# Expert tiles fetched and scattered by index per tile, and log(1+e) taken directly in the first mixer phase

## The chip, the cores and the metric

The program runs on one core of a Trainium2 chip. The metric is the device time of one execution in microseconds, and the number to predict is the median over several executions of the changed kernel. Everything is float32 except one mask in bfloat16.

## The reference, cut to what matters

A vision tower of two layers works on 64 images, which give 64 x 37 = 2368 tokens of width 192. Layer 0 is a patch embedding, a selective-scan mixer and an expert layer; layer 1 is a two-direction mixer and a small decision tree. Two places matter here. The first is the softplus inside the first mixer:

```python
delta, B, C = jnp.split(x_dbl, [DT_RANK, DT_RANK + N_STATES], axis=-1)
delta = jax.nn.softplus(delta @ W_dt + b_dt)
```

The second is the expert layer of layer 0: a router gives 8 logits for a token, the two largest experts are taken, their weights are the softmax of the two logits, and the output is the weighted sum of both experts' results, where an expert is `down(silu(gate(z)) * up(z))` with a hidden width of 768. Then layer 1 goes on with the token states plus this sum.

## The kernel before

The token states stay in SBUF as `h_all`, 96 partitions x 2 halves x 2368 tokens. They are cut into 8 chunks of 296 tokens (8 images); for row work a chunk is 4 groups of 74 tokens. The phases follow each other, and each ends when all engines have come to its end:

- `ratio_phase` is the patch embedding and the first mixer, in 8 units of one chunk each. The softplus is max(x,0) + log(1+e) with e = exp(-|x|). ScalarE writes |x| (L1338), max(x,0) (L1340) and e (L1342), then 1+e into the PSUM tile `a_ps` (L1345), and `logs` takes its logarithm (L1359). As 1+e was rounded, VectorE repairs this in `f_soft` with two instructions (L1512, L1514). GpSimd adds the result to max(x,0) (L1037), and VectorE's scan of suffix sums (L1521) waits for that. `f_soft` stands in VectorE's fixed order at state 12 of 16. At the start of the phase SP also writes 4.2 MB of zeros into `z_slots` (L1000).
- `scatter_stage` (L1650) routes. VectorE runs a chain of some 35 small instructions on [74, 32 x 8] tiles. TensorE counts, and the chain ends with `slots` (L1811), which holds for each token and each of its two experts a row in a list of 44 tiles x 128 slots, sorted by expert. Meanwhile the normalized states `z` are loaded from `z_scratch` (L1709), turned to token rows by TensorE (L1846), copied by ScalarE (L1825), and written into their slots by GpSimd with indirect DMAs (L1742): one for 74 tokens and one expert, so 64 in all. The expert weights, 24 loads of 576 KB, are issued by SP in between (L1713).
- `tile_stage` (L1863) works through the 44 tiles. SP loads tile k+2 from `z_slots` by a plain DMA (L1908) once TensorE has turned tile k, and stores results into `y_slots` (L1912). TensorE's order in tile k is: gate and up for the first half (L1961), turn of the next tile's rows `z_t(k+1)` (L1951), turn of the second hidden half of tile k-1 (L1970), gate and up for the second half, the product with the down weights of tile k-1 (L1978), turn of the first hidden half. VectorE's `y_c(k-1)` (L2043) copies the result of tile k-1 out of PSUM at the end of tile k.
- `gather_stage` (L2080) reads the two result rows of each token by 64 indirect DMAs from GpSimd (L2114), multiplies by the softmax weights (L2127), adds both (L2130), turns them back (L2144) and adds them to `h_all` (L2133).
- `mix_phase` is the second mixer, and `tree_phase` the tree. The change leaves both as they are.

Engines run their own instruction orders, written out by hand, and wait on semaphores. GpSimd's queue is in order too: an instruction that waits holds back all behind it.

Of the kernel before, what the change touches and what calls it, by code (L numbers as in the profile page):

```python
# [816 lines left out]
def ratio_phase(nc, t, h_all, logits_all, ident, mean_w, eps_ln, one):  # L817
    LOGITS = EXPERTS
    UNITS = CHUNKS
    with ExitStack() as ctx:  # L820
# [15 lines left out]
        zero_row = sb("zero_row", [SLOTS, D], F32)  # L836
        ln_one = sb("ln_one", [128, 1], F32)
# [61 lines left out]
        s_soft = sem("s_soft")  # L899
# [62 lines left out]
        def _(sp):  # L962
# [61 lines left out]
        def _(pool):  # L1024
# [9 lines left out]
            def f_dx(f):  # L1034
                pool.wait_ge(s_soft, f * 2 + 2)
# [56 lines left out]
        def _(pe):  # L1092
# [112 lines left out]
            class Run:  # L1205
                def front(self, f):
# [23 lines left out]
                    pe.wait_ge(s_soft, 2)  # L1230
                    f_var(2)

                def main(self, x, tail, front):
                    for s in range(STATES):
# [31 lines left out]
                        if s == 11 and tail is not None:  # L1266
                            if front is not None:
                                pe.wait_ge(s_soft, front * 2 + 2)
# [3 lines left out]
                        if s == 12:  # L1272
                            if tail is not None:
                                t_mean(tail)
                            elif front is not None:
                                pe.wait_ge(s_soft, front * 2 + 2)
# [24 lines left out]
        def _(act):  # L1301
# [6 lines left out]
            a(ln_one[:, :], one[:, :], ACT.Ln).then_inc(s_seta, 1)  # L1308
# [26 lines left out]
            def f_abs(f):  # L1335
# [7 lines left out]
                act.wait_ge(s_args, f * 2 * J + 2 * J)  # L1343
                act.wait_ge(s_log1p, f * 3 + 1)
                a(ps_3, flat(ex[:, :, :]), ACT.Identity, bias=one[:, :]).then_inc(s_log1p, 1)  # L1345
# [9 lines left out]
            def logs(f, norms):  # L1355
                use_set("natural_log_exp_and_others")
                if f is not None:
                    act.wait_ge(s_log1p, f * 3 + 2)
                    a(lnx[:, :], ps_3, ACT.Ln).then_inc(s_log1p, 1)  # L1359
# [90 lines left out]
        def _(dve):  # L1450
# [16 lines left out]
            v_.tensor_scalar(half_id[:, :], ident[:, :], 0.5, None, ALU.mult).then_inc(s_seta, 1)  # L1467
            dve.wait_ge(s_seta, 4)
            v_.tensor_scalar(half_a[:, :], b.a[:, :], -0.5, None, ALU.mult).then_inc(s_seta, 1)
            dve.wait_ge(s_seta, 5)  # L1470
# [38 lines left out]

            def f_soft(f):  # L1510
                dve.wait_ge(s_log1p, f * 3 + 3)
                v_.scalar_tensor_tensor(ps_3, ps_3, -1.0, flat(ex[:, :, :]), ALU.add, ALU.subtract).then_inc(s_soft, 1)  # L1512
                dve.wait_ge(s_soft, f * 2 + 1)
                v_.scalar_tensor_tensor(lnx[:, :], lnx[:, :], ln_one[:, :], ps_3, ALU.subtract, ALU.subtract).then_inc(s_soft, 1)  # L1514
# [44 lines left out]
            class Run:  # L1559
                def front(self, f):  # L1560
# [14 lines left out]
                    f_soft(f)  # L1575
# [3 lines left out]
                def main(self, x, tail, front):  # L1579
                    for s in range(STATES):  # L1580
# [4 lines left out]
                        if s == 12 and front is not None:  # L1585
                            f_soft(front)
# [36 lines left out]
def expert_phase(nc, t, h_all, route_all, ident):  # L1623

    with ExitStack() as ctx:
# [3 lines left out]
        def sem(name):  # L1633
            return ctx.enter_context(nc.semaphore(f"b_{name}"))

        share = [sb(f"share{i}", [TP, GROUPS], F32) for i in range(2)]
        slots = sb("slots", [TP, GROUPS * 2], U32)
        tile_expert = sb("tile_expert", [1, TILES], I32)
        with (
            nc.sbuf_tensor("b_w_gate", [DP, EXPERTS, DH, HID], F32) as w_gate,  # L1640
            nc.sbuf_tensor("b_w_up", [DP, EXPERTS, DH, HID], F32) as w_up,
            nc.sbuf_tensor("b_w_down", [128, EXPERTS, HK, D], F32) as w_down,
        ):
            s_w = sem("s_w")
            scatter_stage(nc, t, route_all, ident, share, slots, tile_expert, w_gate, w_up, w_down, s_w)
            tile_stage(nc, t, ident, tile_expert, w_gate, w_up, w_down, s_w)
        gather_stage(nc, t, h_all, ident, share, slots)


def scatter_stage(nc, t, route_all, ident, share, slots, tile_expert, w_gate, w_up, w_down, s_w):  # L1650

    with ExitStack() as ctx:
# [20 lines left out]
        steps_t = sb("steps", [TP, TILES], F32)  # L1673
# [13 lines left out]
        idx = [sb(f"idx{i}", [TP, TG * 2], U32) for i in range(2)]  # L1687
        ps_zt = [pb(f"ps_zt{i}", [128, 2, BANK], F32) for i in range(2)]
        ps_rank = pb("ps_rank", [128, BANK], F32)
        ps_tot = pb("ps_tot", [128, BANK], F32)  # L1690

# [8 lines left out]
        s_idx = sem("s_idx")  # L1700
        s_issue = sem("s_issue")
        s_scat = [sem(f"s_scat{i}") for i in range(2)]
        block = ctx.enter_context(nc.Block())
        SCAT = 16 * TG * 2

        @block.sync
        def _(sp):
            def load_z(c, i):
                sp.dma_start(zc[i][:, :, :], t["z_scratch"][:, :, bass.ds(c * CT, CT)]).then_inc(s_zc[i], 16)  # L1709

            def load_w(e):
# [3 lines left out]
            load_z(0, 0)  # L1715
            load_z(1, 1)
            sp.dma_start(below[:, :], t["below"]).then_inc(s_const, 16)
            sp.dma_start(steps_t[:, :], t["steps"]).then_inc(s_const, 16)
            for c in range(CHUNKS):
                load_w(c)  # L1720
                if c + 2 < CHUNKS:
                    sp.wait_ge(s_tr, c + 1)
                    load_z(c + 2, c % 2)

        @block.gpsimd
        def _(pool):
# [4 lines left out]
            pool.wait_ge(s_r, SLOT_STEPS)  # L1731

            def chunk(c, half, i):
                since(pool, s_scat[i], half * SCAT)
                g.tensor_copy(idx[i][:, :], slots[:, bass.ds(c * TG * 2, TG * 2)]).then_inc(s_idx, 1)
                pool.wait_ge(s_idx, c + 1)
# [649 lines left out]
```

## Time and profile before

| what | value |
|---|---|
| median of 3 runs (lowest, highest) | 2411.02 us (2408.59, 2417.02) |
| profiled execution: its own time, its span | 2409.96 us, 2407.9 us |
| PE, PEld busy | 1760.5 us (73%), 1109.3 us (46%) |
| DVE, ACT, POOL busy | 1533.3 us (64%), 1164.1 us (48%), 1491.8 us (62%) |
| mean granted TensorE clock | 0.839 |
| first mixer phase with the embedding | 0 to about 778 us |
| scatter stage | about 778 to 919 us |
| tile stage | about 919 to 1276 us |
| gather stage | about 1276 to 1404 us |
| second mixer and tree | 1404 to 2408 us |

PE is TensorE's matmul part and PEld its weight load, DVE is VectorE, ACT is ScalarE, POOL is GpSimd, SP is SyncE, which only issues DMAs. A line of the timeline says when an instruction or a run of like instructions began, how long it took, and in brackets how long the engine was idle before it and what released it. The bound moves from stage to stage, so the whole-span shares say little; each stage is read for the wait that ends last in it.

### The profile page before, as it was taken

What the parts mean: (1) busy time and instruction counts of PE and PEld (TensorE: products, weight loads), DVE (VectorE), ACT (ScalarE), POOL (GpSimd) and SP (SyncE); (2) the same over time, 40 slices, a digit from 0 to 9 for tenths busy, and PEclk for the clock granted to TensorE, in tenths of its full rate; (3) what the DMA queues carried; (4) which work ended last, traced back from release to release, by engine and by line L of the source; (5) the groups of instructions that cost most, each with busy time, mean ns of one, the idle gap of its engine ahead of it and who ended that gap; (6) DMA issues with size and microseconds to landing.
All of it is one profiled execution on the core that took longest, in us unless ns stands there. A gap on an engine that the chain in (4) does not pass through costs nothing. (4 is left out here: it accounts for less than half of the span.)

```text
span 2407.9 us, 22591 instructions
## 1 busy us (share of the span) xinstructions
PE 1760.5 (73%) x6372; PEld 1109.3 (46%) x6373; DVE 1533.3 (64%) x1477; ACT 1164.1 (48%) x2482; POOL 1491.8 (62%) x783
## 2 busy tenths in 40 slices
PE   6677766766856107999992037988989899989876
PEld 4444434433423104777771025555555555555533
DVE  1278777877786101233231224999999999898994
ACT  0388768677764001111110005766666666666640
POOL 0377767677774671000005725999999998999990
PEclk9779878877877558999996557989999999999986
DMA  3412021111210920000001112322223222222201
GB/s 133 168 51 80 33 79 58 56 65 51 85 34 24 242 68 25 25 26 23 26 22 28 32 46 85 111 86 97 81 87 106 81 81 81 81 87 99 103 36 31
DMA packets 74581, 169.35 MB, mean 70 GB/s; under 512 B 21627, under 2 KB 43260, under 8 KB 74524
## 3 DMA queue, kind: packets, MB, share of 16 engines
q1 hardware_dynamic: 58140, 161.12, 20.4%
q0 software_dynamic: 16384, 7.55, 1.6%
q8 instruction: 26, 0.43, 0.1%
q14 instruction: 31, 0.25, 0.0%
HBM read 151.53 MB, written 16.83 MB: 70 GB/s over the span
## 5 line engine op out<-in xcount | busy, mean ns | idle before, releaser
L379 POOL TENSOR_TENSOR c_val<-c_dx,c_rows 128x888 f32<-128x888 f32 x256 | 538.8, 2133 | 3.3 <-POOL c_dx L369 3.0
L451 PE MATMUL c_ps_y<-c_val,ident 128*128 128x444 f32 x1024 | 427.0, 564 | 22.3 <-DVE c_val L761 20.1
L756 DVE TENSOR_TENSOR_SCAN c_dec<-c_dec,c_val 128x888 f32<-128x888 f32 x192 | 385.0, 2005 | 57.1 <-ACT c_dec L678 49.1
L1530 DVE TENSOR_TENSOR_SCAN a_dec<-a_dec,a_val 128x888 f32<-128x888 f32 x128 | 257.4, 2011 | 88.4 <-ACT a_dec L1375 79.3
L451 PEld LDWEIGHTS c_ps_y<-c_val,ident 128*128 128x128 f32 x1024 | 200.6, 200 | 207.4 <-issue 162.2
L1050 POOL TENSOR_TENSOR a_val<-a_dx,a_rows 128x888 f32<-128x888 f32 x128 | 263.6, 2068 | 34.7 <-PE a_ps_y L1113 34.1
L1113 PE MATMUL a_ps_y<-a_val,a_half_id 128*128 128x444 f32 x512 | 245.2, 625 | 52.8 <-DVE a_val L1542 37.0
L2032 DVE TENSOR_TENSOR e_hid<-e_act_g,e_ps_gu 128x384 f32<-128x384 f32 x88 | 48.8, 554 | 332.7 <-ACT e_act_g L2014 330.2
L1055 POOL TENSOR_TENSOR a_val<-a_val,a_rows 128x888 f32<-128x888 f32 x80 | 177.4, 2217 | 125.8 <-DVE a_val L1537 124.3
L1375 ACT ACTIVATE a_dec<-a_delta,a_m_a 128x288 f32<-128x288 f32 x384 | 172.0, 490 | 146.0 <-DVE a_dec L1454 144.4
L2108 POOL COPY g_idx<-b_slots 74x8 uint32 (+1 forms) x8 | 1.6, 204 | 366.3 <-ACTq L2082 366.3
L384 POOL TENSOR_TENSOR c_val<-c_val,c_rows 128x888 f32<-128x888 f32 x64 | 182.9, 2857 | 61.8 <-DVE c_val L756 59.8
L1387 ACT ACTIVATE a_ratio<-a_suffix,a_shift,a_half_a 128x296 f32<-128x296 f32 x384 | 212.9, 620 | 0.0
L761 DVE TENSOR_TENSOR c_val<-c_dec,c_rows 128x888 f32<-128x888 f32 x192 | 207.8, 1082 | 6.6
L1113 PEld LDWEIGHTS a_ps_y<-a_val,a_half_id 128*128 128x128 f32 x512 | 110.6, 221 | 164.5 <-issue 85.2
L2014 ACT ACTIVATE e_act_g<-e_ps_gu 128x384 f32<-128x384 f32 x88 | 43.2, 491 | 294.3 <-PE e_ps_gu L1961 294.3
L756 DVE TENSOR_TENSOR_SCAN c_val<-c_side,c_val 128x888 f32<-128x888 f32 x64 | 170.2, 2699 | 0.0
L1961 PE MATMUL e_ps_gu<-b_w_gate,e_zxt 96*128 x352 | 129.6, 490 | 0.6 <-ACT e_zxt L2009 0.6
L1961 PE MATMUL e_ps_gu<-b_w_up,e_zxt 96*128 x352 | 129.1, 490 | 0.0
L678 ACT ACTIVATE c_dec<-c_delta,c_mf_a 128x288 f32<-128x288 f32 x288 | 128.4, 487 | 0.0
L678 ACT ACTIVATE c_dec<-c_delta,c_mb_a 128x288 f32<-128x288 f32 x288 | 128.3, 487 | 0.0
L675 ACT ACTIVATE c_dec<-c_zeros 128x24 f32<-128x24 f32 x192 | 36.3, 189 | 172.8 <-DVE c_val L761 165.3
(258 smaller groups left out, 3090.1 us busy)
## 6 DMA issues: line engine op xcount, KB each, us to landing
c_rows<-rows SPq DMA_DIRECT2D x128, 592.0 KB, 5.0
a_rows<-rows SPq DMA_DIRECT2D x64, 592.0 KB, 4.0
a_ratio<-in_x SPq DMA_DIRECT2D x8, 864.0 KB, 4.5
b_w_gate<-in_w_gate SPq DMA_DIRECT2D x8, 576.0 KB, 11.2
b_w_up<-in_w_up SPq DMA_DIRECT2D x8, 576.0 KB, 12.6
b_w_down<-in_w_down SPq DMA_DIRECT2D x8, 576.0 KB, 14.0
z_slots<-a_zero_row SPq DMA_DIRECT2D x1, 4224.0 KB, 22.7
e_zx<-z_slots SPq DMA_DIRECT2D x44, 96.0 KB, 1.9
```

The source lines that it names most:

```text
L379: g.tensor_tensor(val[n % VALS][:, :, :], dx[x.buf][:, :, :], row(n, 0), ALU.mult).then_inc(s_val, 1)
L384: g.tensor_tensor(v, v, row(n, 1), ALU.mult).then_inc(s_cpool, 1)
L451: m = mm(ps_y[:, h, 0:YB], ident[:, :], v[:, h * YB:(h + 1) * YB], start=lead, stop=last)
L678: m = a(d[:, j * CI:(j + 1) * CI, rest], imgs(delta[x.buf][:, j, :])[:, :, rest], ACT.Exp, scale=x.b.a[:, at:at + 1])
L756: v_.tensor_tensor_scan(out, d, v, 0.0, ALU.mult, ALU.add).then_inc(s_scan, 1)
L761: v_.tensor_tensor(val[n % VALS][:, :, :], h, row(n, 1), ALU.mult).then_inc(s_cdir, 1)
L1050: g.tensor_tensor(val[n % VALS][:, :, :], dx[:, :, :], row(n, 0), ALU.mult).then_inc(s_val, 1)
L1055: g.tensor_tensor(v, v, row(n, 1), ALU.mult).then_inc(s_cpool, 1)
L1113: m = mm(ps_y[:, h, 0:YB], half_id[:, :], v[:, h * YB:(h + 1) * YB], start=lead, stop=last)
L1387: m = a(imgs(r[:, j * CT:(j + 1) * CT]), suffix[x % 2][:, j, :, 1:SEQ1], ACT.Tanh, scale=half_a[:, at:at + 1], bias=shift[:, :])
L1530: v_.tensor_tensor_scan(d, d, flat(val[n % VALS][:, :, :]), 0.0, ALU.mult, ALU.add).then_inc(s_scan, 1)
L1961: m = mm(ps_gu[h][:, g_, 0:HH], zxt[i][:, kk, :], w[:, bass.ds(e, 1), kk, h * HH:(h + 1) * HH].rearrange("p a n -> p (a n)"), start=(kk == ...
```

## The change

Two parts are changed. In the first mixer phase, ScalarE's 1+e into PSUM and VectorE's two repair instructions go; ScalarE takes the logarithm of e with a bias of one in one instruction, and GpSimd adds it directly. TensorE, which had waited for the repair before it used `ps` again, waits for max(x,0) instead.

In the expert part the rows are no longer scattered token by token. The routing stage (`route_stage`) writes `z` in token order into `z_rows`, by plain DMAs issued from ScalarE's queue, 74 partitions each; SP issues all weight loads at once. VectorE builds comparison tiles in 8 parts and TensorE multiplies them (64 products, summed in `ps_map`), which gives for each slot of each tile the token (`source`), the output row (`target`) and the softmax weight (`weight`). The tile stage then fetches the 128 rows of a tile by one indirect DMA and spreads its 128 result rows by another, both from GpSimd, and VectorE multiplies by the weight as it copies the result out. The gather stage reads both rows of each token with 8 plain DMAs of 74 partitions and only adds. The 4.2 MB of zeros become one row.

```diff
@@ ratio_phase
-                a(ps_3, flat(ex[:, :, :]), ACT.Identity, bias=one[:, :]).then_inc(s_log1p, 1)
...
-                    a(lnx[:, :], ps_3, ACT.Ln).then_inc(s_log1p, 1)
+                    a(lnx[:, :], flat(ex[:, :, :]), ACT.Ln, bias=one[:, :]).then_inc(s_log1p, 1)
...
-                        if s == 12 and front is not None:
-                            f_soft(front)
@@ route_stage, SP
+            for tile, name in ((below, "below"), (steps_t, "steps"), (codes, "codes"), (spare, "spare")):
+                sp.dma_start(tile[...], t[name]).then_inc(s_const, 16)
+            for e in range(EXPERTS):
+                for tile, dram in ((w_gate, t["w_gate"]), (w_up, t["w_up"]), (w_down, t["w_down"])):
                     sp.dma_start(tile[:, e, :, :], dram[e]).then_inc(s_w, 16)
@@ route_stage, VectorE
+            for i in range(PARTS):
+                if i > 1:
+                    dve.wait_ge(s_map, i - 1)
+                of = is_tile[i % 2]
+                step(tt(of[:, :, 0:TILES], spread(tile_f, i, TILES), steps_b(TILES), ALU.is_equal))
+                step(tt(of[:, :, TILES:], of[:, :, 0:TILES], spread(share_of, i, TILES), ALU.mult))
+                step(tt(of[:, :, 0:TILES], of[:, :, 0:TILES], spread(code_of, i, TILES), ALU.mult))
+                tt(is_row[i % 2][:, :, :], spread(row_f, i, SLOTS), steps_b(SLOTS), ALU.is_equal).then_inc(s_hot, 1)
@@ route_stage, ScalarE
+            def rows(c):
                 act.wait_ge(s_tr, c + 1)
+                if c > 1:
+                    act.wait_ge(s_zr[c % 2], c // 2 * 16)
+                a(zt[c % 2][:, :, :].rearrange("p (b q) d -> p b (q d)", b=2), ps_zt[c % 2][0:TP, :, 0:TG // 2 * D],
                   ACT.Copy).then_inc(s_zt, 1)
+                if c + 2 < CHUNKS:
+                    load_z(c + 2)
+                act.wait_ge(s_zt, c + 1)
+                act.dma_start(t["z_rows"][c * CT:(c + 1) * CT, :].rearrange("(q p) d -> p q d", p=TP),
+                              zt[c % 2][:, :, :]).then_inc(s_zr[c % 2], 16)
@@ route_stage, TensorE
+            for i in range(PARTS):
+                place(i)
+                if i % 2 == 0 and 4 + i // 2 < CHUNKS:
+                    rows(4 + i // 2)
@@ tile_stage
+        @block.gpsimd
+        def _(pool):
+            def fetch(k):
+                if k > 1:
+                    pool.wait_ge(s_z, k - 1)
+                pool.indirect_dma_start(zx[k % 2][:, :], None, t["z_rows"],
+                                        bass.IndirectOffsetOnAxis(source[:, k:k + 1], 0)).then_inc(s_x[k % 2], 16)
+
+            def spread(k):
+                pool.wait_ge(s_yc, k + 1)
+                pool.indirect_dma_start(t["y_rows"], bass.IndirectOffsetOnAxis(target[:, k:k + 1], 0),
+                                        y[k % 2][:, :], None).then_inc(s_st[k % 2], 16)
+
+            fetch(0)
+            fetch(1)
+            for k in range(TILES):
+                if k + 2 < TILES:
+                    fetch(k + 2)
+                spread(k)
...
-                v_.tensor_copy(y[i][:, :], ps_y[:, 0:D]).then_inc(s_yc, 1)
+                v_.tensor_scalar(y[i][:, :], ps_y[:, 0:D], weight[:, bass.ds(k, 1)], None, ALU.mult).then_inc(s_yc, 1)
@@ gather_stage
+            for c in range(CHUNKS):
+                if c >= GOT:
+                    sp.wait_ge(s_mix, c - GOT + 1)
+                sp.dma_start(got[c % GOT][:, :, :, :],
+                             t["y_rows"][2 * c * CT:2 * (c + 1) * CT, :].rearrange("(q p k) d -> p q k d", p=TP, k=2)
+                             ).then_inc(s_got[c % GOT], 16)
```

## Rows read from the trace of the kernel before

**Rows 1.** Stages: us, busy PE, PEld, DVE, ACT, POOL (x instructions), clock, DMA share, GB/s.

```profile
777.80:919.50 141.70, 13.68 (x68) 10.22 (x68) 13.04 (x36) 6.57 (x9) 89.08 (x81) 0.50 0.59 141
919.50:1276.50 357.00, 355.08 (x1584) 255.56 (x1584) 105.75 (x220) 56.35 (x133) 0.00 (x0) 0.99 0.08 24
1276.50:1404.00 127.50, 9.75 (x64) 7.78 (x64) 28.36 (x32) 0.00 (x0) 91.83 (x72) 0.52 0.15 30
```

**Rows 2.** Timeline of one unit of the first mixer phase: start, us, engine, line, [idle <- releaser].

```profile
400.36 1.00 ACT L1345 ACTIVATE a_ps<-a_ex,one 128x888 f32<-128x888 f32 x1
...
410.76 2.02 DVE L1530 TENSOR_TENSOR_SCAN a_dec<-a_dec,a_val 128x888 f32<-128x888 f32 x1 [4.75 <-ACT a_dec L1375]
...
413.96 1.06 DVE L1512 SCALAR_TENSOR_TENSOR a_ps<-a_ps,a_ex 128x888 f32<-128x888 f32 x1
...
415.06 1.14 DVE L1514 SCALAR_TENSOR_TENSOR a_lnx<-a_lnx,a_ln_one,a_ps 128x888 f32<-128x888 f32 x1
...
419.40 1.92 POOL L1037 TENSOR_TENSOR a_delta<-a_delta,a_lnx 128x888 f32<-128x888 f32 x1
```

**Rows 3.** Timeline of the scatter stage, all engines.

```profile
792.81 0.51 DVE L1814 TENSOR_TENSOR s_past<-s_steps,s_ends 1x352 f32<-1x352 f32 x1
...
806.34 1.35 POOL L1742 DMA_INDIRECT z_slots<-s_zt,s_idx  x1 [0.30 <-issue]
...
808.88 1.36 POOL L1742 DMA_INDIRECT z_slots<-s_zt,s_idx  x1 [0.99 <-POOL s_idx L1735]
...
817.36 0.81 ACT L1825 ACTIVATE s_zt<-s_ps_zt 74x768 f32<-74x768 f32 x1 [32.31 <-DMA z_slots<-s_zt,s_idx]
...
818.30 1.49 PE L1846 MATMUL s_ps_zt<-ident,s_zc 96*74 96x96 f32 x8 [18.78 <-ACT s_zt L1825]
...
910.98 1.35 POOL L1742 DMA_INDIRECT z_slots<-s_zt,s_idx  x1 [0.30 <-issue]
...
919.58 0.63 PE L1951 MATMUL e_ps_z<-ident,e_zx 128*96 128x128 f32 x2 [58.21 <-DMA e_zx<-z_slots]
```

**Rows 4.** Timeline of the gather stage.

```profile
1291.48 1.35 POOL L2114 DMA_INDIRECT g_got<-y_slots,g_idx  x1 [0.30 <-issue]
...
1295.96 1.82 DVE L2127 TENSOR_TENSOR g_got<-g_got,b_share 74x768 f32<-74x768 f32 x2 [19.48 <-DMA g_got<-y_slots,g_idx]
...
1394.00 1.35 POOL L2114 DMA_INDIRECT g_got<-y_slots,g_idx  x1 [0.30 <-issue]
...
1398.81 1.82 DVE L2127 TENSOR_TENSOR g_got<-g_got,b_share 74x768 f32<-74x768 f32 x2 [9.62 <-DMA g_got<-y_slots,g_idx]
```

**Rows 5.** Short stretches around the first z and weight loads, columns as in rows 1.

```profile
780.00:780.30 0.30, 0.00 (x0) 0.00 (x0) 0.30 (x1) 0.00 (x0) 0.00 (x0) 0.50 1.10 351
...
781.40:781.50 0.10, 0.10 (x2) 0.10 (x3) 0.10 (x1) 0.00 (x0) 0.00 (x0) 0.50 0.21 36
...
795.00:805.00 10.00, 1.47 (x8) 1.16 (x8) 0.00 (x0) 0.00 (x0) 8.17 (x7) 0.50 1.04 276
```

**Rows 6.** DMA issues of the page: count, KB each, median us to landing.

```profile
e_zx<-z_slots SPq DMA_DIRECT2D x44, 96.0 KB, 1.9
```

**Rows 7.** Timeline of one tile of the tile stage.

```profile
945.03 0.36 DVE L2043 COPY e_y<-e_ps_y 128x192 f32<-128x192 f32 x1 [0.98 <-PE e_ps_y L1978]
...
947.64 0.39 PE L1951 MATMUL e_ps_z<-ident,e_zx 128*96 128x128 f32 x2
...
953.02 0.36 DVE L2043 COPY e_y<-e_ps_y 128x192 f32<-128x192 f32 x1 [0.97 <-PE e_ps_y L1978]
```

**Rows 8.** PE in the first mixer phase around an idle time of 2.55 us.

```profile
470.63 1.66 PE L1113 MATMUL a_ps_y<-a_val,a_half_id 128*128 128x444 f32 x4
...
474.83 2.94 PE L1113 MATMUL a_ps_y<-a_val,a_half_id 128*128 128x444 f32 x4 [2.55 <-DVE a_val L1542]
```

**Rows 9.** PE alone in two stretches of the tile stage: busy, granted clock, DMA.

```profile
919.50:925.50 6.00, 5.36 (x10) 0.50 0.06 16
...
944.60:952.60 8.00, 8.00 (x38) 1.00 0.08 25
```

More of the change, by code:

```diff
@@ L1631, in sb @@
             return ctx.enter_context(nc.sbuf_tensor(f"b_{name}", shape, dt))
[L1633 to L1637, printed above, removed]
         tile_expert = sb("tile_expert", [1, TILES], I32)
+        source = sb("source", [SLOTS, TILES], U32)
+        target = sb("target", [SLOTS, TILES], U32)
+        weight = sb("weight", [SLOTS, TILES], F32)
         with (
@@ L1690, in scatter_stage @@
         ps_tot = pb("ps_tot", [128, BANK], F32)
+        ps_map = pb("ps_map", [128, BANK], F32)
         s_const = sem("s_const")
@@ L1845, in rows, with place @@
                         at = (q % 2) * D + m_ * DP
-                        m = nc.tensor.transpose(ps_zt[i][0:TP, q // 2, at:at + DP], zc[i][:, m_, q * TP:(q + 1) * TP],
+                        m = nc.tensor.transpose(ps_zt[c % 2][0:TP, q // 2, at:at + DP], zc[c % 2][:, m_, q * TP:(q + 1) * TP],
                                                 ident[0:DP, 0:DP])
                 m.then_inc(s_tr, 1)
-            rows(0, 0, 0)
-            rows(1, 0, 1)
-            pe.wait_ge(s_const, 32)
+            def place(i):
+                pe.wait_ge(s_hot, i + 1)
+                for n in range(PART):
+                    m = mm(ps_map[:, 0:2 * TILES], is_row[i % 2][:, n, :], is_tile[i % 2][:, n, :],
+                           start=(i == 0 and n == 0), stop=(i == PARTS - 1 and n == PART - 1))
+                m.then_inc(s_map, 1)
+            rows(0)
+            rows(1)
+            pe.wait_ge(s_const, 64)
             pe.wait_ge(s_r, HIT_STEPS)
@@ L2121, in _ @@
             v_ = nc.vector
-            def chunk(c, half, i):
-                dve.wait_ge(s_got[i], half * GOT + GOT)
-                for k in range(2):
-                    w = share[k][:, bass.ds(c * TG, TG)].unsqueeze(2).broadcast_to([TP, TG, D])
-                    v_.tensor_tensor(got[i][k][:, :, :], got[i][k][:, :, :], w, ALU.mult).then_inc(s_scaled, 1)
-                dve.wait_ge(s_scaled, c * 2 + 2)
-                since(dve, s_mt, c - 1)
-                v_.tensor_tensor(mix[i][:, :, :], got[i][0][:, :, :], got[i][1][:, :, :], ALU.add).then_inc(s_mix, 1)
-                dve.wait_ge(s_mt, c + 1)
-                here = h_all[:, :, bass.ds(c * CT, CT)]
-                v_.tensor_tensor(here, here, ps_m[i][0:DP, :, 0:CT], ALU.add).then_inc(s_h, 1)
```

242 lines of the change are left out of this document (106 added, 136 removed).

## The prediction, made before the changed kernel was run

> **What bounds the kernel now.** I read the profile in this order: the stage windows first, then the timeline of each stage that the change touches, and last the waits at the ends of the stages. In the windows [rows 1] the reader sees three stages of quite different kinds. In the scatter stage GpSimd has 89 of 142 us and TensorE 14. In the tile stage TensorE is busy for 355 of 357 us at a granted clock of 0.99, so it is the bound and all else is cover. In the gather stage GpSimd has 92 of 127.5 us. In the first mixer phase VectorE leads a tight round of VectorE, ScalarE and GpSimd, with short idle times behind ScalarE [rows 2].
>
> **Softplus.** Removed per unit are ScalarE's 1.00 us and VectorE's 1.06 + 1.14 us [rows 2]. VectorE's pair stands in its fixed order with nothing idle ahead of it, so its 2.2 us are on the path. ScalarE's 1.00 us stands ahead of a scan for which VectorE sat idle 4.75 us behind ScalarE, so it counts too. That is at most 3.2 us a unit. GpSimd's add begins at 419.40, 3.2 us after the repair ends, because it comes after GpSimd's own products; so GpSimd, not the repair, may set that one place. I take 2.8 us for 8 units, -22 us; the bounds are -8 (ScalarE's microsecond alone) and -26. The new wait of TensorE on max(x,0) is met earlier than the old one and costs nothing.
>
> **Routing stage.** Before, the 64 scatters come one every 1.65 us (1.35 and 0.30), with 0.99 us more at each chunk, from the end of the slots at 792.8 to 910.98, and the first turn of a tile starts at 919.58 [rows 3]. The new stage has three chains.
> The comparisons: a product or compare over 352 columns takes 0.51 us [rows 3], and one over 768 columns 0.91 (1.82 for two) [rows 4]. By that slope 1024 columns take 1.2 us. So a part costs VectorE 3 x 0.55 + 1.3 = 3 us and 8 parts 24 us. TensorE runs 16 passes a part, at 0.19 each (8 in 1.49) [rows 3] also 3 us. They would end near 818, and the weight loads cover them; without that cover they cost 24 us.
> The weights: 14.2 MB, with 1.8 MB of z read and 1.8 MB stored, at the 276 GB/s that such loads reached [rows 5], are 64.5 us from 780, so 844.5. TensorE waits for all of them, so -71 us is the most this stage can give.
> The z stores, which are new on ScalarE's queue, and in which a copy waits for the store two before. Their tiles have 74 partitions. The z loads (96 partitions) ran at 351 GB/s; right behind them the only other 74-partition loads, the two small constants, moved 36 GB/s and kept a share of 0.21 of the 16 engines busy [rows 5]. From 351 GB/s one engine carries 22, so 36 is the work of about two. I take two engines, 44 GB/s, for 74 partitions; the bounds are 36 and 351. The Trainium skill's page "DMA: Bandwidth & Descriptors", section "Why a DMA increments its semaphore by 16 and not by 1", says that a DMA from SP or ACT runs on the largest number of engines up to 16 that divides its slowest dimension, which for 74 is 2; by the rule this term and the gather's are as I take them, and a spread over 16 engines would be rival C.
> A store of 227 KB is then 5.2 us alone. Beside the weight loads it shares those two engines. What such company does is in the last scatter of a chunk: 11.0 us from issue to release (806.34 to 817.36) [rows 3] against 4.5 in the gather stage [rows 4], for 57 KB over all engines. A store of four times that on two engines I take to end only with the weights, at 844.5; then seven more follow, 36 us, and 2 us to land as for a plain store or load [rows 6]: 883. Before, 8.6 us pass from the last scatter's issue to the first turn [rows 3]; less 4.5 for that scatter and 1.9 for the plain load [rows 6] the stage change is 2.2. With it and one fetch (0.99 + 4.5) the first turn comes at 891. So -28 us; bounds -71 (stores hidden) and -10.
>
> **Tile stage.** This is the largest term. GpSimd's order is fetch(k+3) behind spread(k), and spread(k) waits for y_c(k). Before, y_c comes at the end of a tile (945.03), and the turn that needs the next-but-two tile's rows starts at 947.64, 2.6 us later [rows 7]; SP's plain loads had been issued well ahead and the turn waits for nothing. Now between the two lie: y_c 0.36; the start of an indirect DMA after another instruction 0.99 [rows 3] (0.3 if only the gap between two DMAs applies); the spread's 1.35 and 0.30; the fetch from issue to the released engine, 4.5 to 4.8 [rows 4], I take 4.7. Sum 7.7 us, from 2.6. From the turn to the next y_c are 5.4 us [rows 7]. So the round becomes 7.7 + 5.4 = 13.1 us where it is 8.0 now. The Trainium skill's page "DMA: Bandwidth & Descriptors", section "Anatomy of one DMA", gives 2.0 us and bytes over 436 GB/s for a DMA of this kind, an estimate of 3.6 us with the 1.35 of issue for 98 KB. The trace does not agree, it has 4.5 to 4.8, and the sum goes by the trace; by the page it would be 45 us less.
> The clock comes on top. TensorE is idle for 7.7 - 2.6 = 5 us in each round. In the first mixer phase an idle time of 2.55 us is followed by four passes in 2.94 us that had taken 1.66 just before [rows 8], and after the long idle time ahead of the tile stage the clock stays at its lower level, 1.2 GHz (granted 0.50), for 6 us [rows 9]; at 2.4 GHz a whole tile is 8.0. With 5 us at the lower level, half of that is lost: 2.5 us. Round 15.6 us. It holds for 41 rounds (tiles 3 to 43; the first three are fetched ahead): 41 x 7.6 = +312 us. Bounds: 12.2 us a round (start 0.3, landing 4.5, clock kept), +172; and above, if the issue time grows with the rows (128 for 74, 2.34 for 1.35, twice), 17.6, +394. The multiply in y_c has the same size as the copy and costs nothing.
>
> **Gather stage.** Before 127.5 us [rows 1]. After: landing of the last spread 5.5, stage change 2.2, 3.64 MB at 44 GB/s 83, landing and the last chunk's add, turn and add 5: 96 us, so -32. At 36 GB/s it is -14, on all engines (276 GB/s) -102.
>
> **Sum.** -22 - 28 + 312 - 32 = +230 on the profiled execution's own time of 2409.96 us (span 2407.9 and 2 us around it), which is 1 us under the median: 2640 us.
>
> **Rivals.**
> A, the other side: the fetch stays hidden and the tile stage keeps its 8.0 us. For it: GpSimd has only 3.3 us of issue in 8 us. Against it: its queue is in order and the spread stands first. Then 2410 - 82 = 2328 us. It decides from a round under 8.0 + 82/41 = 10.0 us; the lowest sum of rows is 12.2.
> B, the clock keeps its higher level, as TensorE is still at work in 8 of 13 us: round 13.1, 41 x 5.1 = +209, 2537 us; 2500 with the low bounds. Rows 8 speak against it.
> C, 74 partitions use all engines: routing -71, gather -102: 2410 - 22 - 71 - 102 + 312 = 2527 us. The 36 GB/s were of small pieces, which is for it.
> D, issue grows with rows: 2410 + 394 - 82 = 2722 us.
>
> **How the numbers follow.** The forecast as summed 0.50, with its own range of 2580 to 2690; A 0.06, B 0.20, C 0.12, D 0.12. The range that leaves out about 2 in 10 goes from B's low end to a little past D: 2495 to 2740. A change under 0.3% can't be told from none here. Faster 0.06 (A), within 0.3% 0.01, slower 0.93.
>
> **What would show it.** Right: in the tile stage a turn every 15 us with an idle time of 4 to 5 us behind the fetch, a granted clock well under 0.99, and a stage of some 670 us; z stores of 5 us each after the weights; a gather stage of about 96 us with little DMA share; the first mixer phase 22 us shorter. Wrong: fetches that land within 3 us of y_c, a GpSimd issue of much more or less than 1.35 us, or gather loads above 200 GB/s.

## The result, and the profile after

The changed kernel takes 2442.91 us (median of 4 runs, 2432.17 to 2461.21), the kernel before 2409.81 (4 runs); the ratio is 1.014 with a 95% interval of 1.0072 to 1.0209. It is slower, as forecast, but by 33 us where 230 were forecast, and 2442.91 lies below the range, which began at 2495.

The stage windows of the changed kernel, cut at the first routing reduction, the first turn of a tile, the last y_c and the last add of the gather stage (columns as in rows 1):

```profile
0.00:748.50 748.50, 522.94 (x1744) 314.31 (x1745) 521.07 (x548) 506.56 (x965) 491.94 (x260) 0.83 0.20 67
748.50:856.90 108.40, 40.27 (x196) 37.97 (x196) 36.74 (x76) 6.68 (x9) 2.10 (x2) 0.50 0.67 166
856.90:1349.60 492.70, 402.15 (x1584) 273.70 (x1584) 111.39 (x220) 60.92 (x133) 83.24 (x85) 0.91 0.06 17
1349.60:1440.70 91.10, 9.78 (x64) 7.81 (x64) 13.57 (x17) 0.00 (x0) 0.97 (x1) 0.52 0.12 41
1440.70:2445.90 1005.20, 839.68 (x2912) 512.68 (x2912) 851.47 (x627) 586.77 (x1366) 821.22 (x379) 0.89 0.24 82
```

The same cuts through the kernel before, which are not quite those of [rows 1]:

```profile
0.00:779.10 779.10, 534.98 (x1744) 319.77 (x1745) 539.21 (x565) 514.04 (x974) 492.69 (x260) 0.82 0.20 70
779.10:919.60 140.50, 13.71 (x69) 10.28 (x70) 12.68 (x34) 6.57 (x9) 88.66 (x72) 0.50 0.59 142
919.60:1276.10 356.50, 355.06 (x1584) 255.50 (x1584) 105.40 (x219) 56.35 (x133) 0.00 (x0) 0.99 0.08 24
1276.10:1403.80 127.70, 9.75 (x64) 7.78 (x64) 28.70 (x33) 0.00 (x0) 91.83 (x72) 0.52 0.15 30
```

The second column is the stage's length. Set against the forecast:

| stage | before | after | change | forecast |
|---|---|---|---|---|
| first mixer phase | 779.1 | 748.5 | -30.6 | -22 |
| routing | 140.5 | 108.4 | -32.1 | -28 |
| tile stage | 356.5 | 492.7 | +136.2 | +312 |
| gather | 127.7 | 91.1 | -36.6 | -32 |
| second mixer, tree | 1004.1 | 1005.2 | +1.1 | 0 |
| sum | 2407.9 | 2445.9 | +38.0 | +230 |

Three of the four terms are within 9 us. Of the 192 us between the two sums 176 are in the tile stage, so that is where the reader should look. There the granted clock fell from 0.99 to 0.91, TensorE's busy time for the same 1584 matmuls rose from 355.06 to 402.15, and it was idle for 90 us where it had been idle for 1.4. One round in the timeline of the changed kernel (to be read against [rows 7]):

```profile
937.08 1.46 PE L1969 MATMUL e_ps_gu<-b_w_gate,e_zxt 96*128 x4
937.14 0.42 DVE L2051 TENSOR_SCALAR e_y<-e_ps_y,b_weight 128x192 f32<-128x192 f32 x1 [1.07 <-PE e_ps_y L1986]
...
937.84 0.99 POOL L1928 DMA_INDIRECT y_rows<-e_y,b_target  x1 [7.93 <-DVE e_y L2051]
...
939.13 0.97 POOL L1923 DMA_INDIRECT e_zx<-z_rows,b_source  x1 [0.30 <-issue]
...
942.12 0.42 PE L1959 MATMUL e_ps_z<-ident,e_zx 128*96 128x128 f32 x2 [2.30 <-DMA e_zx<-z_rows,b_source]
...
942.70 1.96 PE L1969 MATMUL e_ps_gu<-b_w_gate,e_zxt 96*128 x4
```

The chain is the one that was forecast: y_c, the spread, behind it the fetch, and the turn that waits for the fetch. But it is 4.98 us long from y_c (937.14) to the turn (942.12), and 4.80 on average over the 41 rounds, not 7.7. The last line shows the clock: the same four passes that took 1.46 us at 937.08 take 1.96 after the idle time. The waits over the whole stage (engine, operation, what it waited for: us in total, times, longest):

```profile
POOL y_rows L1928 <- DVE e_y L2051: 394.0, 43, 17.1
PE e_ps_z L1959 <- DMA e_zx<-z_rows,b_source: 98.1, 42, 9.1
```

Of TensorE's 98.1 us, 9.1 are the first wait, ahead of the first turn. The other 41 are 89.0, or 2.17 us a round. That is nearly all the idle time of the stage. The rest of the +136 us is 47 us of longer matmuls.

### The profile page after: what moved, and what is told of

It is laid out like the page before. It is cut to its first block and busy times, and to the rows that moved or that the text cites. A ratio compares the mean times of both kernels' runs of the same rounds, so it can differ in the third digit from the quotient of the medians.

```text
span 2445.9 us, 22381 instructions
## 1 busy us (share of the span) xinstructions
PE 1814.8 (74%) x6500; PEld 1146.5 (47%) x6501; DVE 1534.2 (63%) x1487; ACT 1160.9 (47%) x2473; POOL 1399.5 (57%) x727
## 3 DMA queue, kind: packets, MB, share of 16 engines
q1 hardware_dynamic: 40762, 150.02, 18.5%
## 5 line engine op out<-in xcount | busy, mean ns | idle before, releaser
L1048 POOL TENSOR_TENSOR a_val<-a_dx,a_rows 128x888 f32<-128x888 f32 x128 | 275.1, 2159 | 18.0 <-PE a_ps_y L1111 17.3
L1928 POOL DMA_INDIRECT y_rows<-e_y,b_target x44 | 43.5, 988 | 396.7 <-DVE e_y L2051 396.7
L1053 POOL TENSOR_TENSOR a_val<-a_val,a_rows 128x888 f32<-128x888 f32 x80 | 164.9, 2062 | 116.1 <-DVE a_val L1525 115.2
L1969 PE MATMUL e_ps_gu<-b_w_gate,e_zxt 96*128 x352 | 147.3, 546 | 0.6 <-ACT e_zxt L2017 0.6
L1969 PE MATMUL e_ps_gu<-b_w_up,e_zxt 96*128 x352 | 144.6, 538 | 0.0
```

What stands on the lines that cost most here:

```text
L1048: g.tensor_tensor(val[n % VALS][:, :, :], dx[:, :, :], row(n, 0), ALU.mult).then_inc(s_val, 1)
L1969: m = mm(ps_gu[h][:, g_, 0:HH], zxt[i][:, kk, :], w[:, bass.ds(e, 1), kk, h * HH:(h + 1) * HH].rearrange("p a n -> p (a n)"), start=(kk == ...
```

## The experiments

**One: the order of GpSimd's queue.** Nothing but the place of the fetch changes.

```diff
             fetch(1)
+            fetch(2)
             for k in range(TILES):
-                if k + 2 < TILES:
-                    fetch(k + 2)
+                if k + 3 < TILES:
+                    fetch(k + 3)
                 spread(k)
```

> The changed kernel with GpSimd's queue in another order: the fetch for tile k+3 now stands ahead of the spread of tile k; all transfers and buffers are the same. Theory Q (the stall of the tile stage, 2.17 us idle and 0.93 us of lost clock a round, comes only from the fetch standing behind a spread that waits for y_c): the round falls from 11.2 to 8.0 us, the stage by about 136 us, TensorE's granted clock in it returns to 0.99, and the whole goes from 2443 to about 2305 us, 4% below the kernel before. Theory P (indirect fetches from scattered rows are themselves too slow beside the spreads, or the two share engines): a fetch still lands late, the round stays above 9.5 us, and the whole above 2370.

Measured: 2309.69 us, ratio 0.9588 (0.9565 to 0.9611). A round and the stage's window:

```profile
1007.51 0.99 POOL L1928 DMA_INDIRECT y_rows<-e_y,b_target  x1 [5.84 <-DVE e_y L2052]
...
1009.22 0.38 PE L1960 MATMUL e_ps_z<-ident,e_zx 128*96 128x128 f32 x2
```

```profile
852.80:1209.80 357.00, 355.56 (x1584) 255.79 (x1584) 107.66 (x219) 56.36 (x133) 83.19 (x85) 0.99 0.08 24
```

The turn at 1009.22 has no wait in brackets: its rows had been fetched ahead of the spread at 1007.51. The stage is back at 357 us and at a clock of 0.99. Theory Q is shown: the place of the fetch in the queue made the whole 136 us, idle time and clock together. The transfers themselves, 44 fetches and 44 spreads, cost nothing when they stand in time.

**Two: the softplus alone**, the log(1+e) edit in the kernel before, with the waits that go with it.

```diff
-                a(ps_3, flat(ex[:, :, :]), ACT.Identity, bias=one[:, :]).then_inc(s_log1p, 1)
...
-                    a(lnx[:, :], ps_3, ACT.Ln).then_inc(s_log1p, 1)
+                    a(lnx[:, :], flat(ex[:, :, :]), ACT.Ln, bias=one[:, :]).then_inc(s_log1p, 1)
...
-                            f_soft(front)
```

> The kernel before with the softplus part of the change alone (log of 1+e taken directly), the expert part untouched. My sum said -22 us, bounds -8 to -26; the profile of the changed kernel has the first mixer phase 30 us shorter. If all of the 30 us are softplus: 2380 us, ratio 0.9875. If part of it comes from elsewhere in the change (the clearing of the slots, which wrote 4.3 MB at the start and is gone): 2388 us or so, ratio 0.991.

Measured: 2380.06 us, ratio 0.9876 (0.9849 to 0.9902), 27 us by the medians. The window of its first phase:

```profile
0.00:749.30 749.30, 523.01 (x1744) 314.26 (x1745) 521.17 (x549) 506.53 (x965) 491.96 (x260) 0.83 0.21 73
```

This phase is 29.8 us shorter than before and as long as with the whole change (748.5), so all of the 30 us are softplus and none is the clearing of the slots.

**Three: z stores and y loads in two pieces.**

```diff
-                act.dma_start(t["z_rows"][c * CT:(c + 1) * CT, :].rearrange("(q p) d -> p q d", p=TP),
-                              zt[c % 2][:, :, :]).then_inc(s_zr[c % 2], 16)
+                for a_, b_ in ((0, 64), (64, TP)):
+                    act.dma_start(t["z_rows"][c * CT:(c + 1) * CT, :].rearrange("(q p) d -> p q d", p=TP)[a_:b_],
+                                  zt[c % 2][a_:b_, :, :]).then_inc(s_zr[c % 2], 16)
...
```

and the same for the y loads on SP's queue.

> The changed kernel with each z store and each y load made as two DMAs, partitions 0 to 63 and 64 to 73; bytes, order and buffers the same. Theory E (a DMA over 74 partitions runs on two DMA engines, which makes a z store 5.4 us and a y load 9.4 us): a y load falls to under 3 us, the gather stage from some 95 to some 40 us, the routing stage gets shorter by at most 10 us because TensorE's and VectorE's passes for the map end at 848 there in any case; whole 2443 - 60 = 2383 us. Theory R (the loads are slow for another reason, the row size of 1.5 KB or DRAM): the pace stays near 9 us a chunk and the whole within 15 us of 2443.

Measured: 2372.33 us, ratio 0.9853 (0.9801 to 0.9905). First the gather stage of the changed kernel, then of this one:

```profile
1371.86 0.96 DVE L2124 TENSOR_TENSOR g_mix<-g_got 74x768 f32<-74x768 f32 x1 [21.86 <-DMA g_got<-y_rows]
1381.25 0.95 DVE L2124 TENSOR_TENSOR g_mix<-g_got 74x768 f32<-74x768 f32 x1 [8.44 <-DMA g_got<-y_rows]
```

```profile
1349.70 0.95 DVE L2127 TENSOR_TENSOR g_mix<-g_got 74x768 f32<-74x768 f32 x1 [16.01 <-DMA g_got<-y_rows]
1352.03 0.95 DVE L2127 TENSOR_TENSOR g_mix<-g_got 74x768 f32<-74x768 f32 x1 [1.37 <-DMA g_got<-y_rows]
```

A chunk of 454 KB comes every 9.4 us (48 GB/s) as one DMA and every 2.4 us as two. How many engines carry the undivided loads can be read from a window over them in the changed kernel, whose last two columns are the DMA share and GB/s:

```profile
1360.30:1440.00 79.70, 9.78 (x64) 7.81 (x64) 12.47 (x16) 0.00 (x0) 0.00 (x0) 0.50 0.13 46
```

A share of 0.13 of 16 engines is the work of about two. The stage windows of the kernel with the cut:

```profile
745.90:826.90 81.00, 40.75 (x197) 38.03 (x198) 36.75 (x77) 6.68 (x9) 2.10 (x2) 0.50 0.84 222
826.90:1333.30 506.40, 414.73 (x1584) 280.72 (x1584) 111.38 (x220) 61.05 (x133) 83.46 (x85) 0.89 0.06 17
1333.30:1368.40 35.10, 9.77 (x64) 7.79 (x64) 13.47 (x17) 0.00 (x0) 0.97 (x1) 0.55 0.53 107
```

The gather stage falls from 91.1 to 35.1 us and the routing stage from 108.4 to 81.0, together 83 us. The median fell by 71. In between, the tile stage, which is the same code, took 506.4 us in this profile and 492.7 in the other, at a clock of 0.89 against 0.91: what the clock takes there varies from run to run, and the changed kernel's own runs range over 29 us.

In the routing stage I had expected at most 10 us, as I took VectorE's and TensorE's work for the map as its floor. That work had itself been late. In the timeline of the changed kernel (ACTq is ScalarE issuing a DMA):

```profile
756.21 30.87 ACTq L1817 DMA_DIRECT2D s_zc<-z_scratch  x1
...
787.12 5.02 ACTq L1828 DMA_DIRECT2D z_rows<-s_zt  x1
792.19 0.23 ACT L1836 ACTIVATE s_ex<-s_gap 74x32 f32<-74x32 f32 x1 [35.19 <-issue]
...
812.38 0.81 ACT L1823 ACTIVATE s_zt<-s_ps_zt 74x768 f32<-74x768 f32 x1 [19.96 <-DMA z_rows<-s_zt]
...
818.15 0.81 ACT L1823 ACTIVATE s_zt<-s_ps_zt 74x768 f32<-74x768 f32 x1 [4.96 <-DMA z_rows<-s_zt]
...
847.98 0.20 DVE L1805 SCALAR_TENSOR_TENSOR s_unused<-s_ps_map,s_spare 128x44 f32<-128x44 f32 x1 [4.10 <-PE s_ps_map L1860]
```

and the z load of 30.87 us, that of chunk 3, in the kernel with the cut:

```profile
753.88 0.59 ACTq L1817 DMA_DIRECT2D s_zc<-z_scratch  x1
```

ScalarE hung for 36 us in two DMA issues while the weights were loading, and the Exp of the softmax, a quarter of a microsecond of work, stood behind them; VectorE's comparisons wait for it and began at 800, and the map was ready at 848. The hold goes with the undivided z store that was issued just ahead of the load, and not with the weights alone: with the stores cut, the same load was issued in 0.59 us beside the same weight loads, and the map began at 775.67. I took the late Exp for the cause of the late map, and the next experiment tests it.

**Four: the Exp ahead of the z copies**, alone in the changed kernel.

```diff
+            act.wait_ge(s_r, HIT_STEPS + 1)
+            a(ex[:, :], gap[:, :], ACT.Exp).then_inc(s_ex, 1)
             rows(0)
             rows(1)
-            act.wait_ge(s_r, HIT_STEPS + 1)
-            a(ex[:, :], gap[:, :], ACT.Exp).then_inc(s_ex, 1)
```

> The changed kernel with nothing but the Exp put ahead of the first z copies on ScalarE. In the changed kernel it stood behind two DMA issues that held ScalarE for 36 us, and the map was ready only at 848. If that hold is what made the map late: the Exp comes before 756, the map's products end well before the weights do at about 812, all z copies from then on wait for stores at 5.5 us each, and the first turn comes 4 to 5 us earlier, the routing stage 104 instead of 108.4 us. If the comparisons or TensorE's passes were slow by themselves: the map is still not ready before 840 and the stage stays at 108.

Measured: the Exp came at 753.80 and VectorE's comparisons at 764, but the map and the first turn did not come earlier; the stage took 108.4 us as in the changed kernel, and the whole 2447.48 in one run:

```profile
753.80 0.23 ACT L1834 ACTIVATE s_ex<-s_gap 74x32 f32<-74x32 f32 x1 [11.22 <-DVE s_gap L1746]
...
812.82 1.50 PE L1853 MATMUL s_ps_zt<-ident,s_zc 96*74 96x96 f32 x8 [44.90 <-DMA s_zc<-z_scratch]
...
814.11 3.60 PE L1860 MATMUL s_ps_map<-s_is_tile,s_is_row 74*128 74x88 f32 x16
...
817.75 0.52 DVE L1793 TENSOR_TENSOR s_is_tile<-s_tile_f,s_steps 74x352 f32<-74x352 f32 x1 [47.92 <-PE s_ps_map L1860]
```

My theory falls. VectorE now had two parts ready at once, and then waited 47.92 us for TensorE: its first product for the map stands in its order behind the turn of z chunk 3 (L1853), whose load was issued by ScalarE behind the same hold and landed only with the weights. The map began at 814.11, and at 814.94 in the changed kernel.

**Five and six: how many rows a fetch takes.** Fetches of fewer rows, by groups of 11 tiles.

```diff
+                n = (128, 96, 74, 64)[k // 11]
-                pool.indirect_dma_start(zx[k % 2][:, :], None, t["z_rows"],
-                                        bass.IndirectOffsetOnAxis(source[:, k:k + 1], 0)).then_inc(s_x[k % 2], 16)
+                pool.indirect_dma_start(zx[k % 2][0:n, :], None, t["z_rows"],
+                                        bass.IndirectOffsetOnAxis(source[0:n, k:k + 1], 0)).then_inc(s_x[k % 2], 16)
```

> The changed kernel, but the fetch takes 128 rows for tiles 0 to 10, 96 for 11 to 21, 74 for 22 to 32 and 64 for 33 to 43; the rows above are not fetched in those tiles (that part of the computation is left out). It prices the indirect DMA, which I had taken from fetches of 74 rows (issue 1.35 us, 4.5 to 4.8 us to release) while a fetch of 128 rows took 0.97 and 3.0 us. Theory N (the count of rows that is no multiple of 16 made them slow): 96 and 64 rows issue in under 1 us and release 2.6 to 3.0 us after the start, 74 rows issue in 1.3 us and release 3.5 us or more. Theory L (they were slow because eight stood in one queue): all four counts issue in about 0.97 us and release within 3.0 us, 74 rows too.

> As the kernel with four row counts, with others: tiles 0 and 1 fetch 128 rows, 2 to 10 80 rows, 11 to 21 72 rows, 22 to 32 100 rows, 33 to 43 118 rows (the rows above are left out of the computation). 74 rows took 1.35 us of issue and 4.6 us to the turn, 64 and 96 rows 0.92 and 2.5 us, 128 rows 0.97 and 2.7 to 3.0 us. Theory M (any count that is no multiple of 16 is dear): 80 rows at 0.92 and 2.5; 72, 100 and 118 all near 1.35 and 4.6 or more. Theory D (what counts is the largest divisor up to 16: 16 for 80, 12 for 72, 10 for 100, 2 for 118): 72 and 100 stay near 0.95 and under 3.2 us, and only 118 is dear, 1.35 us or more and above 4.6 us.

The wholes, 2449.04 and 2473.83 us in one run each, mix four row counts and say little; the single fetches are read. A fetch of 74 rows and one of 64, each with the turn that waits for it, in the timeline of the first of the two kernels:

```profile
1110.71 1.35 POOL L1924 DMA_INDIRECT e_zx<-z_rows,b_source  x1 [0.30 <-issue]
1115.45 0.66 PE L1960 MATMUL e_ps_z<-ident,e_zx 128*96 128x128 f32 x2 [4.18 <-DMA e_zx<-z_rows,b_source]
...
1247.45 0.91 POOL L1924 DMA_INDIRECT e_zx<-z_rows,b_source  x1 [0.30 <-issue]
1249.94 0.42 PE L1960 MATMUL e_ps_z<-ident,e_zx 128*96 128x128 f32 x2 [1.93 <-DMA e_zx<-z_rows,b_source]
```

and two of the second, at 72 and at 118 rows:

```profile
1063.49 0.95 POOL L1924 DMA_INDIRECT e_zx<-z_rows,b_source  x1 [0.30 <-issue]
1066.05 0.42 PE L1960 MATMUL e_ps_z<-ident,e_zx 128*96 128x128 f32 x2 [1.90 <-DMA e_zx<-z_rows,b_source]
...
1296.01 1.65 POOL L1924 DMA_INDIRECT e_zx<-z_rows,b_source  x1 [0.31 <-issue]
1302.00 0.66 PE L1960 MATMUL e_ps_z<-ident,e_zx 128*96 128x128 f32 x2 [5.33 <-DMA e_zx<-z_rows,b_source]
```

| rows | 64 | 72 | 74 | 80 | 96 | 100 | 118 | 128 |
|---|---|---|---|---|---|---|---|---|
| largest divisor up to 16 | 16 | 12 | 2 | 16 | 16 | 10 | 2 | 16 |
| issue, us | 0.91 | 0.95 | 1.35 | 0.91 | 0.92 | 1.01 | 1.65 | 0.97 |
| issue start to turn, us | 2.5 | 2.5 | 4.6 | 2.5 | 2.5 | 2.8 | 5.7 | 2.7 |
| round, us | 10.1 | 10.2 | 13.9 | 10.1 | 10.1 | 11.9 | 15.5 | 11.8 |

These are medians over the tiles of each count, a round from one turn to the next, with 128 rows from the first kernel; the changed kernel itself has 11.2. The rounds also carry what the clock took in that stretch: it was granted at 1.00 over the rounds of 64 rows and at 0.85 over those of 74. Theory L of the first experiment falls. Its theory N fits there, and the second takes it down too, together with M. 74 rows are as dear in a fetch by itself as they were in the kernel before, 4.6 us with 1.35 of issue, though they carry fewer bytes than 128, and 72 and 100 rows are cheap without being multiples of 16. What the dear counts share is their divisor, 2.

**Seven: other cuts of the y loads**, as in experiment three but at partition 64, 37, 72 or 58, by pairs of chunks.

```diff
+        CUTS = (64, 37, 72, 58)
...
+                for a_, b_ in ((0, CUTS[c // 2]), (CUTS[c // 2], TP)):
```

> The changed kernel with the y loads of the gather stage split at another partition in each pair of chunks: 64+10 (chunks 0 and 1), 37+37 (2 and 3), 72+2 (4 and 5), 58+16 (6 and 7). Theory D (a DMA runs on as many engines as the largest number up to 16 that divides its partitions: 74 gives 2, 64 gives 16, 37 gives 1, 72 gives 12, 58 gives 2): with 24 GB/s an engine, as two carried 48 GB/s for 74, a chunk of 454 KB takes about 1.5 us at 64+10, 9.4 us at 37+37 if the halves run on different engines and 19 us if on the same one, 1.6 us at 72+2, and 7.5 us at 58+16. Theory S (two DMAs instead of one are what helps, each with its own share of the engines): all four pairs go at the pace of 64+10, 2.5 us a chunk or less.

The adds of seven of the 8 chunks in its timeline (chunk 5, just behind chunk 4, is left out):

```profile
1353.29 0.95 DVE L2127 TENSOR_TENSOR g_mix<-g_got 74x768 f32<-74x768 f32 x1 [15.64 <-DMA g_got<-y_rows]
...
1354.97 0.95 DVE L2127 TENSOR_TENSOR g_mix<-g_got 74x768 f32<-74x768 f32 x1 [0.72 <-DMA g_got<-y_rows]
...
1373.43 0.95 DVE L2127 TENSOR_TENSOR g_mix<-g_got 74x768 f32<-74x768 f32 x1 [16.82 <-DMA g_got<-y_rows]
...
1394.92 0.95 DVE L2127 TENSOR_TENSOR g_mix<-g_got 74x768 f32<-74x768 f32 x1 [19.86 <-DMA g_got<-y_rows]
...
1396.70 0.95 DVE L2127 TENSOR_TENSOR g_mix<-g_got 74x768 f32<-74x768 f32 x1
...
1406.43 0.95 DVE L2127 TENSOR_TENSOR g_mix<-g_got 74x768 f32<-74x768 f32 x1 [6.31 <-DMA g_got<-y_rows]
1414.38 0.95 DVE L2127 TENSOR_TENSOR g_mix<-g_got 74x768 f32<-74x768 f32 x1 [6.32 <-DMA g_got<-y_rows]
```

The whole took 2427.26 us in one run. 64+10 comes at once, 37+37 takes 18.5 and 21.5 us a chunk, worse than the undivided 9.4, 72+2 had already landed when its turn came, and 58+16 takes 8.0. Theory S falls: it is not the second DMA that helps. Both halves of 37+37 run at the pace of one engine together, so they share it: from 1355 to 1373 us the DMA share is 0.07 of 16 engines, at 24 GB/s.

**Eight: work in TensorE's idle time.**

```diff
             def z_t(k, half, i):
+                for _ in range(8):
+                    nc.tensor.transpose(ps_z[:, 3 * SLOTS:4 * SLOTS], ident[:, :], ident[:, :])
                 pe.wait_ge(s_x[i], half * 16 + 16)
```

> The changed kernel with eight extra transposes of the identity, about 0.2 us each, into an unused part of the PSUM bank, on TensorE just ahead of its wait for the fetched rows in each tile: the idle time of 2.17 us a round is filled with work that nobody needs, in the same place. Theory C (about 0.93 us of each round's 3.1 us surplus is the matmuls running at the lower clock after that idle time): the stage loses some 38 us, 493 to about 455, its clock goes to 0.99, the whole to about 2405 us. Theory W (the clock falls for another reason, or the extra work itself delays the round): the stage stays at 490 us or gets longer, the whole at 2440 or above.

Measured: 2413.52 us, ratio 1.0032 (1.0014 to 1.0051). The window of its tile stage:

```profile
859.00:1316.50 457.50, 402.52 (x1928) 293.15 (x1928) 111.50 (x220) 61.12 (x133) 83.22 (x85) 0.99 0.07 19
```

The kernel does more, and is 29 us faster than the changed kernel: the stage takes 457.5 us instead of 492.7 at a clock of 0.99. This is theory C, with the stage 2 us and the whole 8 us above what it expected. The lower clock was worth 35 us of the 136. The other 12 of the 47 us of longer matmuls had cost nothing: TensorE's idle time, with the transposes in it, is 102 us here and was 90. A round is 10.4 us on average here, 4.80 from y_c to the turn as in the changed kernel and 5.6 from there to the next y_c.

**Nine, ten and eleven: the repairs together.** The order of the first experiment, the split of the third and the Exp of the fourth:

> The three repairs together: fetch(k+3) ahead of spread(k) on GpSimd's queue, z stores and y loads split at partition 64, and the Exp of the routing put ahead of the z copies on ScalarE. If the savings add: order -133 us (2443 to 2310), split -28 us in the routing stage and -56 us in the gather stage, the Exp nothing (with split stores it already came at 756): about 2226 us, ratio 0.925. If the order and the split share a cause (the y loads were slow because spreads were late, for example), it stays above 2250 us.

The same without the Exp:

> The kernel of the three repairs without the third: Exp stands behind the first two z copies again, as in the changed kernel. The routing stage took 86.7 us from its first reduction to the first turn with Exp ahead and 81.0 with Exp behind (the split alone), which was one profile each. If the place of Exp costs those 5.7 us: about 2222 us, 0.3% below the 2227.85 measured. If it was the scatter of single profiles: within 3 us of 2228.

And with the three, and TensorE's order in the routing stage changed too:

```diff
-            rows(2)
-            rows(3)
             for i in range(PARTS):
                 place(i)
-                if i % 2 == 0 and 4 + i // 2 < CHUNKS:
-                    rows(4 + i // 2)
+                if 1 <= i < CHUNKS - 1:
+                    rows(i + 1)
```

> The kernel of the three repairs (2227.85 us) with TensorE's order in the routing stage changed: each part of the map from the first on stands ahead of the turn of a z chunk (map 0, map 1, z 2, map 2, z 3, ...) instead of behind the turns of chunks 2 and 3. The Exp moved alone had not made the map earlier: the comparisons began at 764 instead of 800, but TensorE's first product for the map stood behind the turn of z chunk 3, which had no data until 813. If that order is what makes the map late, here the products start near 765, the map is ready with the weights, near 810, instead of 827, and the first turn comes 8 to 12 us earlier: about 2218 us. If the z stores beside the weights set the end anyway: within 4 us of 2228.

Measured: 2227.85 us, ratio 0.9252 (0.924 to 0.9265); 2229.04, ratio 0.9247 (0.9221 to 0.9273); and 2226.19, ratio 0.925 (0.9231 to 0.9269). The tile and gather stages of the first of the three:

```profile
833.00:1189.40 356.40, 354.90 (x1584) 255.44 (x1584) 107.72 (x220) 56.31 (x133) 83.20 (x85) 0.99 0.08 24
1189.40:1224.10 34.70, 9.76 (x64) 7.79 (x64) 13.57 (x17) 0.00 (x0) 0.97 (x1) 0.56 0.53 108
```

and TensorE's first products for the map in the timeline of the last:

```profile
762.87 7.13 PE L1861 MATMUL s_ps_map<-s_is_tile,s_is_row 74*128 74x88 f32 x32 [10.07 <-DVE s_is_row L1796]
```

The savings of order and split add within 3 us of the 2226 expected. The Exp makes no difference. TensorE's order moves the median by 2 us, less than the runs of one kernel differ: the map starts at 762.87 there, 52 us earlier than in the changed kernel, but its last parts still stand between z chunks, whose copies come one in about 12 us beside the weight loads, held by their stores. There the z data set the pace, not the map. All three beat both kernels compared, the one before by 7.5%.

## Why the prediction was wrong

**Softplus, -22 for -30.6.** The mechanism was right. VectorE's busy time fell by 18.1 us, the 8 x 2.2 that were forecast. The term for ScalarE's instruction was too small: I gave it 0.6 us a unit and at most 1.0, and VectorE's idle time fell by 12.5 us, 1.6 a unit; 9.3 of the 12.5 are in its waits for ScalarE's `a_dec`, which fell from 79.3 to 70.0 us in all. Where the extra 0.6 a unit comes from was not tried.

**Routing, -28 for -32.1.** The weights did end 65 us after the stage's start (forecast 64.5), as this window shows:

```profile
747.50:812.40 64.90, 6.20 (x28) 4.35 (x28) 18.10 (x45) 1.86 (x4) 0.42 (x9) 0.50 0.98 237
```

That the number came out so exactly was luck: the forecast had 17.8 MB at 276 GB/s, and in this window 15.4 MB moved at 237, as most of the z traffic came behind it. The z stores stood still until then, and afterwards came one in 5.5 us (forecast 5.2) [rows 5]. But one step missed: the comparisons and their products, 24 us which the weight loads were to cover and which were to end near 818, ran from 800 and 814 to 848, mostly uncovered. Experiment four shows what held the products: TensorE's order, in which they stand behind the turn of z chunk 3. Its load stood in ScalarE's queue, behind the first z store, which I had myself forecast to be stuck until the weights end; its issue held ScalarE for 30.87 us, and with the stores cut for 0.59. Each queue was followed in the forecast, but not this tie between the two. It cost little, since the six copies from 812.4 on needed the time for their stores anyway: at 5.5 us each the last would have come at about 840, and it came at 844.51, released by TensorE.

**Tile stage, +312 for +136.** This is the step that failed, in its price and not in its form. The queue order and the chain were as forecast. The terms were not (measured: the mean of the 41 rounds):

| us a round | forecast | measured |
|---|---|---|
| y_c | 0.36 | 0.42 |
| start of the spread | 0.99 | 0.28 |
| spread's issue and gap | 1.65 | 1.29 |
| fetch, issue to turn | 4.7 | 2.81 |
| sum, y_c to turn | 7.7 | 4.80 |
| turn to y_c at the higher clock | 5.4 | 5.6 |
| clock | 2.5 | 0.9 |
| round | 15.6 | 11.3 |

The first four terms make 2.9 us a round, 119 us of the miss of 176, and 78 of these are the fetch. The clock makes 1.6 us a round or 66: it falls in some rounds only, and the idle time ahead of it was 2.2 us, not 5. The way from the turn to y_c was 0.2 us longer, which gives 8 back. The main mis-sized term is the fetch. I had priced it from [rows 4], and experiments five and six show what those rows were: fetches of 74 rows, which cost 4.6 us and 1.35 of issue in this queue too, while 128 rows cost 2.7 and 0.97. With my price in place, the rounds of 74 rows took 13.9 us against the 15.6 forecast; so the sum's form holds. As an estimate from that round, 41 such rounds would have made the stage about 41 x 5.9 = 240 us longer. (The last four fetches of the stage took 3.6 us each; why was not tried.) The two lower bounds, 12.2 us a round and 2495 for the whole, failed for the same reason: both ends came from 74-row DMAs. A lower end was in the rows: the plain load of the same 128 rows takes 1.9 us [rows 6]. With it the fetch is estimated at 1.35 + 1.9 = 3.25 us, and with the low start of 0.3 the round is 0.36 + 0.3 + 1.65 + 3.25 + 5.4 = 11.0, the tile stage +123 and the whole about 2450 with the other terms as they were. A range down to there would have come within 8 us of the result, where mine missed it by 52.

The Trainium skill's page "DMA: Bandwidth & Descriptors", section "Why a DMA increments its semaphore by 16 and not by 1", says that a DMA runs on the largest number of engines, up to 16, that divides its slowest dimension, for DMAs that GpSimd issues as well as for SP's and ScalarE's, and that SP's and ScalarE's take the lowest-numbered ones. The runs agree: 74, 118 and 58 are slow, 64, 72 and 100 are not, and two loads of 37 partitions share one engine. I used the rule for the z stores and the y loads, where the forecast came within a few microseconds, and did not see that it also spoke of the rows from which I took the price of the fetch. From the same page of the Trainium skill, section "Anatomy of one DMA", I had an estimate of 3.6 us with 1.35 of issue; it is 3.2 with the 0.97 measured. I wrote that the trace did not agree. It was the trace of another DMA; the fetch in question took 2.7 us in the median and 3.6 at most.

**Gather, -32 for -36.6.** Two engines at 22 GB/s gave 83 us for the loads; they took 77.3 from the first issue at 1360.33 to the last add, one in 9.4, 24 GB/s an engine. The last spread and the stage change took 10.7 us ahead of them (forecast 7.7), and 3 followed (forecast 5). The count of two engines was right, but the row that I read it from could not carry it: that window [rows 5] is 0.1 us long, its share of 0.21 is the work of 3.4 engines and not of two, and weight loads had been issued from 779.96 on. Rival C was ruled out by the runs, not by that row.

**The rivals.** A, the fetch hidden, would have needed a round under 10.0 us for the sign to turn; the measured round was 11.3, and 10.4 without the clock loss, so the sign was a close thing. The other order in the queue hides the fetch, as experiment one shows. B, a clock that keeps its higher level, comes nearest in mechanism, since the clock did so for most of the time; its 2537 us carried the same price of the fetch and is 94 off. C is refuted by experiments three and seven, D by the issue times: 128 rows cost less than 74.

## What to carry to other kernels

Price a DMA from rows that have its partition count, not only its kind and size: here a fetch of 74 rows took 1.7 times as long as one of 128, and the plain loads gained a factor of four from a cut at partition 64. In an in-order queue put what the bound engine needs next ahead of what waits for that engine's result; here that one line was worth 133 us. And when a part is called covered, follow the in-order engine that must run it back to what stands ahead of it there.

## What the runs showed of the hardware

- A DMA issue can hold its engine: 30.87 us for one z load and 5.02 for a z store on ScalarE, behind an undivided store of 74 partitions and beside 14.2 MB of weight loads. With that store cut at partition 64 the load's issue took 0.59 us beside the same weights.
- GpSimd's issue of an indirect DMA goes more by the divisor of the row count than by the count: 0.91 to 1.01 us for 64, 72, 80, 96, 100 and 128 rows, 1.35 for 74, 1.65 for 118.
- More work can be less time: eight needless transposes a tile kept the granted clock at 0.99 instead of 0.91 and took 29 us off the changed kernel.
